# A two-layer decoder: products that nobody reads ahead of TensorE's waits in the first layer's attentions

**Trace summary.** How to read it: one execution, slowest core, us unless ns; L and a number is a source line. 1 busy time by engine, 2 the same in 40 slices (tenths; PEclk the granted TensorE clock), 3 DMA queues, 4 the chain that set the end, 5 groups by cost and what they waited for, 6 DMA issues and landing times.

```text
span 1811.6 us, 23611 instructions
## 1 busy us (share of the span) xinstructions
PE 1459.6 (81%) x8416; PEld 1067.8 (59%) x8416; DVE 695.6 (38%) x1826; ACT 388.2 (21%) x741; POOL 328.7 (18%) x446
## 2 busy tenths in 40 slices
PE   3978688887883767347988899788979879999997
PEld 2545455454452656226865676576667657777776
DVE  3024554445543334234434433433343224343433
ACT  1423223333231222011112111211211122221211
POOL 0000220302204445303220421143012000000000
PEclk9966766667665999759867985987688679999999
DMA  5300000000001688400000000000000001101100
GB/s 164 100 1 1 7 1 3 3 0 3 4 4 30 206 234 238 142 12 9 19 21 2 21 12 15 2 24 20 4 1 1 0 9 29 31 29 30 35 24 27
DMA packets 68102, 68.80 MB, mean 38 GB/s; under 512 B 14888, under 2 KB 61514, under 8 KB 68042
## 3 DMA queue, kind: packets, MB, share of 16 engines
q1 hardware_dynamic: 59850, 51.11, 9.5%
q0 software_dynamic: 8192, 16.82, 3.5%
HBM read 57.35 MB, written 10.55 MB: 37 GB/s over the span
## 4 chain that ended last, share of the span: by engine, by line
PE 58%; DVE 13%; issue 12%; POOL 7%; DMA 4%; ACT 3%; SPq 2%; POOLq 0%; DVEq 0%; ACTq 0%
PE bank L1037 11%; PE bank L1049 7%; POOL karea L576 4%; PE bank L727 3%; DMA wdn<-in_L_ffn_down_proj 3%; PE bank L757 3%; PE bank L967 3%; DVE nmx L1096 3%; PE bank L954 3%; PE bank L978 2%; PE bank L741 2%; PE bank L1017 2%; PE bank L995 2%; PE bank L992 2%; PE bank L804 2%
## 5 line engine op out<-in xcount | busy, mean ns | idle before, releaser
L1096 DVE TENSOR_REDUCE nmx<-bank 128x4 f32<-128x512 f32 x160 | 103.0, 686 | 133.1 <-PE bank L757 132.5
L967 PE MATMUL bank<-xnT,wqc 128*96 128x128 f32 x1024 | 145.6, 304 | 0.0
L967 PEld LDWEIGHTS bank<-xnT,wqc 128*96 128x96 f32 x1024 | 134.7, 186 | 7.6 <-issue 5.0
L1049 PE MATMUL bank<-ye,karea 88*128 88x256 f32 x576 | 135.8, 379 | 0.0
L504 POOL TENSOR_TENSOR var<-mv,eps 128x1 f32<-128x1 f32 x48 | 9.0, 188 | 692.0 <-DVE mv L1078 669.1
L1037 PE MATMUL bank<-qT,wh 128*88 128x512 f32 x288 | 127.9, 444 | 5.4 <-DVE wl L1381 5.4
L576 POOL TENSOR_TENSOR karea<-karea 96x512 f32<-96x512 f32 x64 | 82.3, 1304 | 264.4 <-DVE karea L1276 264.4
L1385 DVE TENSOR_TENSOR karea<-karea,bank 88x512 f32<-88x512 f32 x72 | 49.2, 683 | 187.8 <-ACT karea L706 187.8
L1049 PEld LDWEIGHTS bank<-ye,karea 88*128 88x128 f32 x576 | 108.9, 189 | 20.3
L1037 PE MATMUL bank<-kT,wh 128*88 128x512 f32 x288 | 114.3, 397 | 0.0
L1037 PE MATMUL bank<-qT,wl 128*88 128x512 f32 x288 | 114.3, 397 | 0.0
(11 more groups left out here) (227 smaller groups left out, 2492.5 us busy)
## 6 DMA issues: line engine op xcount, KB each, us to landing
area<-in_w_gu SPq DMA_DIRECT2D x64, 192.0 KB, 3.1
yrows<-ye SPq DMA_DIRECT2D x64, 128.0 KB, 3.1
area<-in_w_gu SPq DMA_DIRECT2D x18, 352.0 KB, 3.2
wdn<-in_L_ffn_down_proj SPq DMA_DIRECT2D x64, 96.0 KB, 3.2
ye<-in_w_d SPq DMA_DIRECT2D x18, 176.0 KB
yg<-in_wq_x SPq DMA_DIRECT2D x8, 256.0 KB, 2.6
ye<-in_wo_x SPq DMA_DIRECT2D x8, 256.0 KB, 2.8
yg<-in_w_kc_q SPq DMA_DIRECT2D x8, 192.0 KB, 3.1
```

Of the source, the lines that this page charges most:

```text
L967: last = pe.matmul((PA, PB)[half][u][0:HQ, 128 * h:128 * h + 128], wqc[:, c, lo:lo + HQ], xnT[u][:, c, :], start=(c == 0), stop=(c == KC - 1))
L1049: last = pe.matmul(bank[4 + q][:, 0:D], af[th][:, f, 128 * q:128 * q + 128], wfd[:, u, f, :], start=(f == 0), stop=(f == 1))
L1096: m = dve.tensor_reduce(nm[:, 4 * half:4 * half + 4, row], bank_[:].rearrange("p (g t) -> p g t", g=4), AX.X, ALU.max, negate=True)
```

**Old kernel.**

| | us |
|---|---|
| median of 3 runs | 1816.1 (1813.68 to 1817.19) |
| the profiled execution's own time | 1815.12 |
| its span | 1811.6 |
| TensorE busy (8416 products) | 1459.6 (81%) |
| VectorE busy | 695.6 (38%) |
| ScalarE busy | 388.2 (21%) |
| GpSimd busy | 328.7 (18%) |
| mean granted TensorE clock | 0.803 |

**Task.**

```python
x = x + _L0_attn_ref(_layernorm(x), W_attn, b_attn, W_proj, b_proj)   # 32 heads of 8, causal, alibi
x = x + _L0_xattn_ref(_layernorm(x), ctx_512, ctx_512)                # 32 query heads, 8 key heads of 8
x = x + _L0_ffn_ref(_layernorm(x), router_weight, ...)                # 64 experts, top 8
...
# an attention:
scores = jnp.einsum('bhqd,bhkd->bhqk', q, k) / jnp.sqrt(jnp.float32(D))
probs = jax.nn.softmax(masked(scores), axis=-1)
attn = jnp.einsum('bhqk,bhkd->bhqd', probs, v)
```

**Modification.** A helper `stream_on` issues products of the bf16 identity with the bf16 mask, 128 columns wide times n, into a PSUM region that a later product of the same stream writes anew (`start=True`) before anybody reads it. In layer 0 alone it is called ahead of the wait of a norm's transposes (3 times 256 columns), of the first "kq" (3 times 512), of each "s" but the first (2 times 512), of each product with the values (3 times 256), and of the output's transposes (3 times 256). With two norms, two attentions of four pairs and one output these are 19 places in a batch. Nothing else is changed.

```diff
         def _(pe):
+            def stream_on(dst, times=1):
+
+                n = dst.shape[1] // 128
+                for _ in range(times):
+                    pe.matmul(dst.rearrange("p (g t) -> p g t", g=n), identb[:], maskq[:].unsqueeze(1).broadcast_to([128, n, 128]),
+                              start=True, stop=True, skip_group_check=True)
+
             def norm_turn(s, u, p, k):
+                if s is SA:
+                    stream_on(PD[u][:, 0:D], 3)
                 s[u].wait(pe, "xn", p, k)
...
             def attention(s, u, p, what, a, n, queries, keys, values):
-                off, sg_, s = OFF[a], stream[u], s[u]
+                off, sg_, s, dense = OFF[a], stream[u], s[u], s is SA
...
                 if what == "kq":
                     if n == 0:
+                        if dense:
+                            stream_on(PC[u][:], 3)
                         s.wait(pe, "qkv_sb", p, 2 if a is X0 else 1)
...
                     if n == 0:
                         s.wait(pe, "kq_sb", p, off["kq"] + a.banks)
                     else:
+                        if dense:
+                            stream_on(PC[u][:], 2)
                         s.wait(pe, "s_max", p, off["s"] + 2 * n)
...
                     if n >= 1:
+                        if dense:
+                            stream_on((PC, PD)[(n - 1) // 2][u][:, 256 * ((n - 1) % 2):256 * ((n - 1) % 2) + 256], 3)
                         s.wait(pe, "st_exp", p, off["s"] + 2 * n)
...
             def out_turn(s, u, p):
+                if s is SA:
+                    stream_on(PD[u][:, 0:D], 3)
                 s[u].wait(pe, "on_sb", p, 1)
```

**Outcome.** Change in run time: +0.7%.

The kernel after took 1826.32 us, median of 7 runs (1820.11 to 1832.56), against 1813.76 us before (7 runs): a ratio of 1.007 with a 95% interval of 1.0047 to 1.0093. It is slower by 12.6 us, although the granted clock of the whole program rose from 0.803 to 0.83.

The account below looks back on a forecast made before the run. Layer 0's attentions were taken as held back by TensorE's low clock (busy 364.83 of 450 us at 0.66): 56 us gain less 24 us unhidden filler leaves 32, cut to 20 for stretches staying low; 1796 us, range 1754 to 1838.

Parts of the forecast that it names:

- That filler would raise the clock, and part of the stage stay low: Layer 0's attentions: filler before waits adds TensorE activity against clock falls, but long busy stretches stay low; gain 20 us.
- 56 us as the gain before the filler's price: Layer 0's attentions: wholly at the high clock level the stage lasts 394 us instead of 450, 56 us less.
- priced the filler at 73 us: Layer 0: 141,312 filler columns cost 73 us at the high clock level or 132 us at the low one.
- I take two thirds as hidden, which leaves 24 us: Layer 0: two thirds of the filler falls into TensorE's waits; 24 us is paid, 32 us gained if the clock stays high.
- The strongest way to the other side is that the clock stays near 0.66: Layer 0: filler then costs 113 us, idle time hides perhaps 65, kernel about 1864 us; slower by any way: chance 0.32.

**Why the prediction was wrong.**

**The main cause.** The filler ahead of the products with the values stands where TensorE hardly ever waited: 5.2 us in all, at 9 of 64 places. With this filler alone the kernel was slower, 1831.4 against 1813.0 us (ratio 1.0103, 1.0061 to 1.0146): in layer 0's stage it took 42.8 us, against 21.9 us of other TensorE work saved at a clock of 0.69 in place of 0.66 and 6.4 us of idle time used up, a net 14.5 us more. With this filler alone left out of the change, the kernel took 1811.5 us, the time of before (0.9984, 0.9953 to 1.0014), and kept a clock of 0.75 out of 0.77.

**That filler would raise the clock, and part of the stage stay low: right.** The prediction expected filler in TensorE's waits to raise a granted clock of 0.66, with part of the stage left low. The stage's clock rose to 0.77 and the other work fell by 70.9 us, from 380.7 to 309.9. Not all of that is clock. With the same 408 products only 32 columns wide the clock was 0.65, and the other work still came out 15.2 us shorter (403.5 - 38.0 = 365.5), at least in part because a filler's row covers the end of its neighbour's (the filler's row at 333.23 us ends 0.07 us after the next one starts). So the clock gave back an estimated 70.9 - 15.2 = 56 us. In the kernel after, a stretch at 400 to 408 us, busy for 4.00 of 4 us twice running with filler in it, stayed at 0.50 throughout. The prediction also had 56 us as the gain before the filler's price, but for a stage wholly at the high clock and net of longer waits, so that the two figures agree is luck.

**"I take two thirds as hidden, which leaves 24 us": the step that failed.** The prediction priced the filler at 73 us, as if all ran at the high clock, and took two thirds of it to fall into waits. It took 104.3 us, or an estimated 104.3 - 15.2 = 89 us without what its rows cover of their neighbours'. Idle time gave up 20.3 us, or 27.9 without the 7.6 us of new stalls: 27% of the 104.3 us, 31% of the 89. So an estimated 61 us were left to pay in place of 24, and with the stalls they outweigh the 56 us that the clock gave back: 61 + 7.6 - 56 is about the 13 us by which the stage grew. The room was hardly there: all waits at the 152 places with filler were 58.8 us before, less than two thirds of either figure, and 32.7 us after. The prediction read the hiding off the waits for the maxima, up to 1.6 us each, and applied it to all places, 64 of which had next to nothing to hide behind. There three products of 256 columns set the next one back by 0.43 us at the high clock and 0.75 us at the low one. Nor did a faster TensorE wait longer there: with this filler left out, at a clock of 0.75, those waits were again 5.2 us. Where the hiding was read off, the filler broke even: with the two products ahead of each of the maxima's waits alone, 39.8 us of filler brought back 33.6 us of work and 7.1 us of idle time, and the kernel took 1816.7 against 1814.3 us (ratio 1.0005, 0.9982 to 1.0028).

**"The strongest way to the other side is that the clock stays near 0.66": not what happened.** The kernel got slower while the stage's clock rose by 0.11. What was missing among the ways was that the clock rises and the filler still costs more than it returns.

**Stalls at the turn of the loop: seen, but not needed for the loss.** The kernel after has 7.6 us of waits in layer 0's stage that nothing in the profile explains, 2.8 to 2.9 us and 0.7 to 1.2 us at each of two turns of the loop, and the kernel before has none there. With the filler of the norms and of the attention's output left out these are gone, and the kernel still took 1825.4 against 1812.6 us (1.0074, 1.0039 to 1.0108). Over the whole program such stalls grew by 5.1 us, from 5.6 to 10.7. How much of the 12.6 us they are in the change itself stays open.

**What to carry to other kernels.**

Filler that is to keep TensorE's clock up has to be placed by the list of waits, one place at a time: where the row of the place shows no wait, the product behind it starts later by the whole filler. Ask of each place what it costs, what clock it buys and how much idle time it uses. Here the places ahead of the products with the values returned 28.3 us of work and idle time for 42.8 us of filler, those ahead of the maxima's waits 40.7 for 39.8, and no arrangement that was run came out faster than the kernel without filler. A higher granted clock did not mean a shorter time: the stage went from 0.66 to 0.77 and grew by 13.2 us. A thin product is not a free one: three of 32 columns still cost 0.17 us at a place with no wait.

**What the runs showed of the hardware that was not expected.**

The stalls at the loop's turn come and go with the code. With all 408 products of the change they were 7.6 us in layer 0's stage, with 408 products of 32 columns 9.0 us, and with 336, 216, 192 or 96 of the change's products there were none. With 216 of them and 192 thin ones elsewhere, again 24429 instructions, there were none either, and those of layer 1's loop, 5.6 us before, were gone as well.

The Trainium skill, "Runtime: NRT & Kernel Launch", section "Instruction fetch mechanics", says that a taken branch to a place that isn't in the fetched pages stalls the engine. The stalls' place agrees: in the kernel after they begin behind the loop's turns, up to 242.96 and 365.93 us, 123 us or one pass of the loop apart. That a program of the same length had none shows that length alone doesn't decide, and no run here shows what does.

Two of the kernels with filler spread more than the rest. Thirteen runs of the kernel before lay between 1805.5 and 1818.2 us with clocks of 0.797 to 0.803. Ten of the kernel without the norms' and the output's filler lay between 1817.1 us, at a clock of 0.827, and 1843.9 us, at 0.811, and ten of the kernel without the values' filler between 1798.6 us, at 0.828, and 1819.0 us, at 0.819. In both the time followed the clock; what sets the clock of a run stays open.
